# The first attention's back part over two steps, and the maximum's fp16 parts on VectorE

**Profiler page.** How to read it: one execution, slowest core, us unless ns; L and a number is a source line. 1 busy time by engine, 2 the same in 40 slices (tenths; PEclk the granted TensorE clock), 3 DMA queues, 4 the chain that set the end, 5 groups by cost and what they waited for, 6 DMA issues and landing times. The chain is left out here.

```text
span 1650.4 us, 35595 instructions
## 1 busy us (share of the span) xinstructions
PE 1339.3 (81%) x13578; PEld 920.0 (56%) x13578; DVE 1044.2 (63%) x2600; ACT 775.3 (47%) x1427; POOL 674.3 (41%) x1211
## 2 busy tenths in 40 slices
PE   3777789889988987788877987789777988997674
PEld 1455456556655654466545755466544666665552
DVE  3455566676657775776757775676767676656353
ACT  2334345645645455455545555446545555533131
POOL 3433323432642345333553345333553444443431
PEclk9976689999989999999999999999999999898555
DMA  5100001000000000010000100001000100100000
GB/s 134 43 7 7 8 8 31 8 1 14 1 8 13 20 7 8 8 32 8 1 8 14 26 7 8 8 14 25 2 1 8 26 1 7 26 1 14 18 2 13
DMA packets 43289, 24.63 MB, mean 15 GB/s; under 512 B 23408, under 2 KB 42992, under 8 KB 43120
## 3 DMA queue, kind: packets, MB, share of 16 engines
q1 hardware_dynamic: 40704, 21.43, 5.0%
q10 hardware_dynamic: 2416, 0.91, 0.2%
HBM read 20.24 MB, written 2.10 MB: 14 GB/s over the span
## 5 line engine op out<-in xcount | busy, mean ns | idle before, releaser
L868 ACT ACTIVATE P<-pR 120x512 f32<-120x512 f32 (+1 forms) x384 | 208.4, 594 | 297.8 <-PE pR L550 297.3
L1058 POOL TENSOR_TENSOR rstd<-ve,half 128x1 f32<-128x1 f32 x96 | 54.8, 571 | 521.9 <-DVE ve L1315 521.9
L1226 DVE TENSOR_TENSOR sc<-pR,mask 128x480 f32<-128x480 f32 x256 | 155.8, 650 | 117.9 <-PE pR L519 56.4
L1236 DVE TENSOR_REDUCE smax<-sc 128x8 f32<-128x960 f32 (+1 forms) x192 | 224.9, 1172 | 3.5 <-DVE dcol L1443 0.4
L653 PE MATMUL pY<-w,ffn_buf 128*128 128x128 f32 (+1 forms) x1536 | 215.8, 284 | 10.4 <-DVE ffn_buf L1391 10.4
L653 PEld LDWEIGHTS pY<-w,ffn_buf 128*128 128x128 f32 (+1 forms) x1536 | 192.8, 195 | 22.2 <-issue 15.1
L997 POOL TENSOR_SCALAR split<-qk 128x128 f16<-128x128 f32 (+1 forms) x288 | 89.9, 337 | 194.2 <-ACT vaug L843 141.1
L853 ACT ACTIVATE splitT<-pM 128x1024 f16<-128x1024 f16 x96 | 98.3, 1024 | 100.5 <-PE pM L490 99.9
L1226 DVE TENSOR_TENSOR sc<-pR,causal 128x512 f32<-128x512 f32 x128 | 82.2, 684 | 99.4 <-POOL Pq L1035 59.1
L563 PE MATMUL pO<-P,vaug 120*32 120x128 f32 (+1 forms) x3072 | 122.9, 309 | 4.3 <-ACT P L868 4.1
L563 PEld LDWEIGHTS pO<-P,vaug 120*32 120x32 f32 (+1 forms) x3072 | 90.9, 123 | 46.3 <-issue 32.0
(11 more groups left out here) (258 smaller groups left out, 2956.2 us busy)
## 6 DMA issues: line engine op xcount, KB each, us to landing
mask_twice<-in_mask SPq DMA_DIRECT2D x32, 120.0 KB, 3.1
x0T<-in_xT SPq DMA_DIRECT2D x8, 256.0 KB, 2.8
x<-in_x SPq DMA_DIRECT2D x8, 256.0 KB, 2.9
out<-yout SPq DMA_DIRECT2D x8, 256.0 KB, 2.5
ctxBT<-in_ctxT SPq DMA_DIRECT2D x8, 240.0 KB, 2.8
ctxET<-in_ctxT SPq DMA_DIRECT2D x8, 240.0 KB, 2.8
mask<-in_mask SPq DMA_DIRECT2D x8, 240.0 KB, 3.0
ffn_buf<-in_w SPq DMA_DIRECT2D x1, 1408.0 KB, 8.2
```

The source lines that it names most:

```text
L868: act.activation(P[0:mw(st), j, :, :], bank_of("T", k, j)[0:mw(st), :].rearrange("p (g c) -> p g c", g=NQ), ACT.Exp).then_inc(s_exp, 1)
L1226: dve.tensor_tensor(sc[:, j, :, 0:m], bank_of("S", k, j)[:, 0:NQ * m].rearrange("p (g c) -> p g c", g=NQ), mask.unsqueeze(1).to_broadcast( ...
L1236: dve.tensor_reduce(smax[:, u % 2, js, :], sc[:, js, :, 0:mw(st)], AX.X, ALU.max).then_inc(s_max, 1)
```

**Old kernel.**

| what | us |
|---|---|
| median of 3 runs (lowest, highest) | 1650.03 (1646.59, 1651.75) |
| the profiled execution: time, span | 1652.2, 1650.4 |
| busy: TensorE, VectorE, ScalarE, GpSimd | 1339.3, 1044.2, 775.3, 674.3 |
| a step from one score split to the next on TensorE, with B's back part in it (606.67 to 619.94) | 13.3 |
| `smax` on VectorE, 192 times, mean | 1.172 |
| `rz` (128x16) on VectorE, reciprocal and product with `mix`, mean | 0.251, 0.235 |
| the four operations of `shift` on GpSimd, mean | 0.334, 0.278, 0.219, 0.314 |

**Computes.**

```python
x = _layernorm(x + _L0_attn_ref(x, ...))   # A: first attention, 16 heads of 8
x = _layernorm(x + _L0_xattn_ref(x, ctx))  # B: cross attention, 120 keys
x = _layernorm(x + _L0_ffn_ref(x, ...))    # C: 8 experts of 352, top 2
x = _layernorm(x + _L1_attn_ref(x, ...))   # D: agent attention
x = _layernorm(x + _L1_xattn_ref(x, ctx))  # E: cross attention
x = _layernorm(x + _L1_ffn_ref(x, ...))    # F: fp8 product
```

```python
att_t = softmax(scores_t); out_t = att_t @ v           # causal
pcs = (att * exp(index_decays)).sum(axis=-2)           # by segment of 64
w = carried(pcs); w = w / (w.sum(-1) + 1e-5)
kv = einsum('bhrs,bshd,bshe->brhde', w, k, v)
out_lin = einsum('brlhd,brhde->bhrle', q, kv)
y = tw * out_t + (1 - tw) * out_lin
return y @ Wc.T
```

**Modification.** The back part of A now runs over two steps: values, transposes, carried sums and `vp` in the step of lag 3, then kv, linear part, transpose, output product and residual in the step of lag 4, in the bank pB in place of pO. In those steps all four expert chunks use pA. Semaphores of the tail are counted for A and for the others apart. The buffers `qk32`, `qT32` and `vaug` are 6 deep, not 4. The slots enter over three more steps in all (119), and the experts' units move with them. `shift` goes from GpSimd, at the start of the next step, to VectorE behind the second maximum, in three operations.

```diff
-DEEP = 4
+DEEP = 6
-ORDER = [("A", 0, 0), ("B", 0, 4), ("A", 1, 8), ("B", 1, 12), ("A", 2, 16), ("B", 2, 20)] + \
-    [(st, n, 24 + 12 * at + late) for at in range(5) for st, n, late in (("A", 3 + at, 0), ("E", at, 4), ("B", 3 + at, 8))] + \
-    [("E", 5, 84), ("E", 6, 93), ("E", 7, 102)]
+ORDER = [("A", 0, 0), ("B", 0, 5), ("A", 1, 9), ("B", 1, 14), ("A", 2, 18), ("B", 2, 23)] + \
+    [(st, n, 27 + 12 * at + late) for at in range(5) for st, n, late in (("A", 3 + at, 0), ("E", at, 4), ("B", 3 + at, 8))] + \
+    [("E", 5, 87), ("E", 6, 96), ("E", 7, 105)]
...
+def bank_of_product(t, x):
+
+    c = SLOT_AT.get(t - 4)
+    return 0 if c and c[0] == "A" else x % 2
...
+        def expert_bank_free(eng, what, n, c):
+
+            if BEFORE[what, n, c] is None:
+                return
+            what, n, c = BEFORE[what, n, c]
+            if what == "G":
+                eng.wait_ge(s_gelu, n * NC + (c + 1))
+            elif what == "V":
+                eng.wait_ge(s_h, n * NC + (c + 1))
+            else:
+                eng.wait_ge(s_res["A"], n * NB + (c + 1))
...
@@ TensorE, step @@
                 if g: scores_split(g)
+                if last: back_kv(c)
                 expert_gate(gates, 0)
...
                 if g: scores(g, 0)
+                if last: back_lin(c)
                 if v: back_oT(v)
...
-                if early: back_yT(v)
-                if v: back_pcs(v)
+                if v and not first: back_yT(v)
+                if last: back_yT(c)
+                if first: back_pcs(v)
...
-                if early: back_out(v)
-                if v: back_pcs_T(v)
+                if v and not first: back_out(v)
+                if last: back_out(c)
+                if first: back_pcs_T(v)
...
-                if v: back_kv(v)
-                if v: back_lin(v)
-                if v and not early: back_yT(v)
-                if v and not early: back_out(v)
...
@@ GpSimd, shift taken out of its step @@
-                pool.wait_ge(s_max, 2 * k + 2)
-                pool.wait_ge(s_splitT, k + 1)
-                pool.tensor_scalar(big, smax[:, u % 2], -1.0 / BIG, None, ALU.mult).then_inc(s_piece, 1)
-                pool.wait_ge(s_piece, k + 1)
-                pool.tensor_scalar(nbig[:], big, BIG, None, ALU.mult).then_inc(s_back, 1)
-                pool.wait_ge(s_back, k + 1)
-                pool.tensor_tensor(nrest[:], nbig[:], smax[:, u % 2], ALU.add).then_inc(s_rest, 1)
-                pool.wait_ge(s_rest, k + 1)
-                pool.tensor_scalar(small, nrest[:], -1.0 / SMALL, None, ALU.mult).then_inc(s_shift, 1)
...
@@ VectorE @@
+                dve.wait_ge(s_max, 2 * k + 2)
+                dve.wait_ge(s_splitT, k + 1)
+                dve.tensor_scalar(big, smax[:, u % 2], -1.0 / BIG, None, ALU.mult).then_inc(s_piece, 1)
+                dve.wait_ge(s_piece, k + 1)
+                dve.scalar_tensor_tensor(out=nrest[:], in0=big, scalar=BIG, in1=smax[:, u % 2], op0=ALU.mult, op1=ALU.add)\
+                    .then_inc(s_rest, 1)
+                dve.wait_ge(s_rest, k + 1)
+                dve.tensor_scalar(small, nrest[:], -1.0 / SMALL, None, ALU.mult).then_inc(s_shift, 1)
...
@@ VectorE, step @@
                 if GATES.get(t - 1): expert_weigh(rest, 1)
+                if last: back_kvm(c)
                 expert_hidden(alone, 0)
...
                 if g: scores(g, 0)
+                if last: back_ylin(c)
                 if v: back_y(v)
...
-                if early: back_res(v)
-                if v: back_vp(v)
+                if v and not first: back_res(v)
+                if last: back_res(c)
+                if first: back_vp(v)
...
-                if v: back_kvm(v)
-                if v: back_ylin(v)
-                if v and not early: back_res(v)
                 if g: maxima(g, 1)
+                if g: shift(g)
```

More of the change, by code:

```diff
@@ L56, in expert_units @@
     return gates, values
[L59 to L63, removed]
+HALVES = [[(32 + 12 * at + 2 * unit, False) for unit in range(6)] for at in range(4)]
+UNITS = [[(14, False), (16, False), (18, True), (19, True), (20, True), (21, False)],
+         [(23, False), (25, False), (27, True), (28, True), (29, True), (30, False)]] + HALVES + \
+    [[(80, False), (82, False), (84, False), (86, True), (87, True), (88, True)],
+     [(92, True), (93, True), (94, True), (95, True), (96, True), (97, True)]]
 GATES, VALUES = expert_units()
@@ L67 @@
 W = [IN["E", n] + 7 for n in range(NG)]
-XT = [(X[n] - 1, 0) if n == 2 else (X[n] - 2, 2) for n in range(NG)]
 def misc_products():
@@ L75, in misc_products @@
         x, y, w = X[n], Y[n], W[n]
-        for place, entry in ((XT[n], ("xT", 0, n)), ((x - 1, XT[n][0] - x + 2), ("router", 0, n)),
+        for place, entry in (((x - 2, 2), ("xT", 0, n)), ((x - 1, 0), ("router", 0, n)),
                              ((y + 1, 1), ("agent", 1, n)), ((y + 1, 2), ("agent", 2, n)),
@@ L101, with expert_bank_uses @@
 SLOTS = list(SLOT_AT.values())
+def bank_of_product(t, x):
+    c = SLOT_AT.get(t - 4)
+    return 0 if c and c[0] == "A" else x % 2
+def expert_bank_uses():
+    uses = []
+    for t in range(T_END):
+        c = SLOT_AT.get(t - 4)
+        uses += [(1, "C", c[2], c[1])] if c and c[0] == "A" else []
+        for what, unit in (("G", GATES.get(t)), ("V", VALUES.get(t))):
+            uses += [(bank_of_product(t, x), what, unit[0], 4 * unit[1] + x) for x in range(4)] if unit else []
+    return uses
+EXPERT_USES = expert_bank_uses()
+EXPERT_BANK = {use[1:]: use[0] for use in EXPERT_USES}
+BEFORE = {use[1:]: next((u[1:] for u in EXPERT_USES[:at][::-1] if u[0] == use[0]), None)
+          for at, use in enumerate(EXPERT_USES)}
 END = {(st, n): k for st, b, n, k, u in SLOTS if b == NB - 1}
@@ L219, in decoder @@
         smax = sb("smax", [128, 2, NJ, NQ])
-        nbig = sb("nbig", [128, NJ, NQ])
         nrest = sb("nrest", [128, NJ, NQ])
@@ L235, in decoder @@
         ylin = sb("ylin", [128, 128])
-        yT = sb("yT", [128, 128])
+        yT, yT_A = sb("yT", [128, 128]), sb("yT_A", [128, 128])
         res = sb("res", [128, 2, 128])
@@ L287, in decoder @@
         s_rz, s_rzt, s_yo = sem("s_rz"), sem("s_rzt"), sem("s_yo")
-        s_rl, s_pcs, s_vp, s_kv, s_kvm, s_lin, s_lin_ev = (sem(n) for n in (
-            "s_rl", "s_pcs", "s_vp", "s_kv", "s_kvm", "s_lin", "s_lin_ev"))
+        s_rl, s_pcs, s_vp, s_kv, s_kvm, s_rsum, s_lin, s_lin_ev, s_ylin = (sem(n) for n in (
+            "s_rl", "s_pcs", "s_vp", "s_kv", "s_kvm", "s_rsum", "s_lin", "s_lin_ev", "s_ylin"))
         s_y = sem("s_y")
-        s_yT, s_yT_ev, s_proj_out = sem("s_yT"), sem("s_yT_ev"), sem("s_proj_out")
-        s_res, s_resb, s_stat, s_mv, s_ve, s_rstd = (sem(n) for n in ("s_res", "s_resb", "s_stat", "s_mv", "s_ve", "s_rstd"))
+        s_yT, s_yT_ev, s_proj_out, s_res, s_stat, s_mv, s_ve, s_rstd = (
+            {st: sem(n + st) for st in "AX"}
+            for n in ("s_yT", "s_yT_ev", "s_proj_out", "s_res", "s_stat", "s_mv", "s_ve", "s_rstd"))
+        s_resb = sem("s_resb")
         s_ln = {"A": sem("s_lnA"), "B": sem("s_lnB"), "E": sem("s_lnE")}
@@ L337, in bank_free, with expert_bank, qkv_free, kind @@
                     eng.wait_ge(s_ddve, DDVE * n + {2: 1, 3: 3, 5: 7, 6: 8, 7: 9, 9: 13, 10: 14, 11: 18}[part])
+        def expert_bank(what, n, c):
+            return (pA, pB)[EXPERT_BANK[what, n, c]]
+        def expert_bank_free(eng, what, n, c):
[8 more added lines that the diff above has]
+                eng.wait_ge(s_res["A"], n * NB + (c + 1))
+        def qkv_free(eng, k):
+            reach(eng, s_pv, k - DEEP + 1)
+            reach(eng, s_lin, a_slots(k - DEEP + 1))
+        def kind(st):
+            return "A" if st == "A" else "X"
+        def count(slot):
+            return a_slots(slot[3]) + 1 if slot[0] == "A" else cross_slots(slot[3]) + 1
         def heads(t):
@@ L559, in values @@
                 pe.wait_ge(s_proj_ev, 2 * k + 2)
-                reach(pe, s_res, k)
+                reach(pe, s_res["X"], cross_slots(k))
+                reach(pe, s_vp, 2 * a_slots(k))
                 for g in range(NQ):
@@ L598, in back_kv @@
                 st, b, n, k, u = slot
-                if st != "A":
-                    return
                 pe.wait_ge(s_vp, 2 * (n * NB + (b + 1)))
-                pe.matmul(pO[:, 0:128], qk32[0:SEG, u % DEEP, 1, :], vp[:], start=True, stop=True)
-                pe.matmul(pO[SEG:128, 128:128 + H], ones[0:SEG, 0:SEG], pcs[:], start=True, stop=True).then_inc(s_kv, 1)
+                expert_bank_free(pe, "C", n, b)
+                pe.matmul(pB[:, 0:128], qk32[0:SEG, u % DEEP, 1, :], vp[:], start=True, stop=True)
+                pe.matmul(pB[SEG:128, 128:128 + H], ones[0:SEG, 0:SEG], pcs[:], start=True, stop=True).then_inc(s_kv, 1)
             def back_lin(slot):
                 st, b, n, k, u = slot
[L607 to L610, removed]
+                pe.wait_ge(s_kvm, n * NB + (b + 1))
+                pe.wait_ge(s_rsum, n * NB + (b + 1))
```

(105 more changed lines are left out.)

**Outcome.** Faster: a run takes 1.1% less time than it did.

The changed kernel took 1632.32 us (median of 4 runs, 1625.72 to 1635.59), the kernel before 1649.17 us beside it: a ratio of 0.9893, 95% interval 0.9856 to 0.9929. It is about 17 us faster, not 70. The profiled execution took 1625.7 us, with a granted TensorE clock of 0.887 over its span (0.897 before).

A forecast was written before the change was run, and what follows sets the result against it. No engine was taken as full where the change acts; TensorE waits on a late VectorE, then becomes the limit. -96 + 24 + 8 + 4 = -60, a little more from earlier queries: 1650 - 70 = 1580 us, between 1540 and 1622.

The forecast's parts named there:

- 8 us for the work that VectorE gains: On VectorE: some 0.75 us of added work in each of 96 slots, mostly in its gaps, charged as 8 us.
- its way to the other side: In pA, chunks wait for readers behind kvm and three VectorE operations; TensorE held 3 us a step, 1675 us; slower: 0.05.
- a gain of 3 us for each slot of A: In 32 steps with A's back part: about 3 of 3.5 us from two VectorE waits (2.0 + 1.5), 96 us won.
- the shared bank: In steps with A's tail: expert chunks that must share pA cost perhaps 4 us.
- the 1.5 us taken off Pq's path: On GpSimd: four operations on the maximum stand ahead of Pq for nearly 1.5 us; the change removes this.
- The three steps more: In the filling of the pipeline: three added steps at an estimated 8 us each, 24 us.
- The last 10 us of the forecast: Beyond the net -60: a little more gain from other attentions' earlier queries, making it 1650 - 70.

**Why the prediction was wrong.**

The forecast was 1580 us, 70 us less; measured were 1632 us, 17 us less. The direction was right, the size was not, and the step that failed is one term of the sum: 8 us for the work that VectorE gains, 0.75 us a slot and "mostly in its gaps". Set beside the kernel that leaves this work on GpSimd, the three operations cost 34 us, and one added wait in the changed kernel gave 42 us back, of a miss of 52.

**The main cause: VectorE's three operations on the maximum run into GpSimd's Pq (the scores of A less the maximum, for the carried sums).** The forecast took its 0.75 us a slot from rows of other 16-column operations, as if each would take 0.25 us whenever it ran; the three took 1.49 us a slot. The second maximum frees both engines at once: VectorE starts its three operations and GpSimd starts Pq, 1.89 us long. The middle operation, which reads two tensors in SBUF, did not move on while Pq ran: it took 182 ns at the median, 836 ns on average, up to 4.23 us. With one more wait, so that Pq starts behind the three operations, the average fell to 291 ns and the kernel took 1590 us, 42 us less than the change as it was made and inside the range of 1540 to 1622 us. With the three operations given back to GpSimd, ahead of Pq as before, it took 1598 us. With the three operations on VectorE and nothing else changed, it took 1653 us beside 1651 before.

**Why 2 us of blocked time weigh so much.** VectorE takes its instructions in order, so kvm (the first product of A's tail, read from its bank) and the reading of an expert chunk stand behind the blocked operation. In the steps that hold A's tail the chunks share pA, and the next may not start before the last is read. In one such step the operation took 2.85 us, since it waited through Pq and through GpSimd's next operation, and TensorE stood 2.23 us before a chunk. As that wait ended, the granted clock fell to 0.50, 1.2 GHz, for 10.2 us, and matmuls of 512 columns took 0.61 to 0.63 us, not 0.38. With Pq behind the operations the same step kept a granted clock of 1.00, which is 2.4 GHz, and took 15.56 us in place of 20.75. So the price was paid less in waiting than in slower matmuls, for which the forecast had no term: over 48 steady steps TensorE stood idle 96 us with and without the added wait, but was busy 639.2 us without it, at a granted clock of 0.94, and 619.1 us with it, at 0.97. And it was paid in few places: the eight steps in which the operation waited through two operations of GpSimd are together 28.1 us longer without the added wait, as much as the two profiled executions are apart. No run separates the clock's part from the stall's.

The forecast had named this chain as its way to the other side (kvm and the three operations ahead of the readers of pA, 3 us in each step with a tail and no gain left, 1675 us), without seeing that the operations would be slow themselves. The gain was not lost whole, and the chain bit in few steps only.

**Step by step.** The forecast counted a gain of 3 us for each slot of A, before the costs, from two waits of VectorE, and both did shrink in the changed kernel: the wait for A's output product from 63.0 to 12.1 us, that of the causal sums for Pq from 59.1 to 7.5 us. With the back part over two steps, and the maximum's parts left on GpSimd, the four steady rounds of 12 steps (from the 35th score split, with which TensorE opens a step, to the 83rd) took 718.4 us, and in the kernel before 750.3: 8.0 us a round, 2.0 us for each slot of A, with the price of the shared bank already in it. The move of the three operations to VectorE alone took the wait for Pq to 6.8 us and won nothing, so the 1.5 us taken off Pq's path are not shown to be worth anything by themselves.

The three steps more were charged with 24 us. Up to the 27th score split, where all three lie, the kernel with the two steps alone took 436.4 us and the kernel before 448.4; three rounds at 8.0 us would have won 24, so by this rough estimate the three steps, with the experts' units that moved beside them, cost 12 us.

The shared bank was charged with 4 us. With all chunks in pA in all steps, 138 chunks more than in the change (68 gates and 70 values), the kernel took 57 us more, 0.41 us a chunk. Most of that lies at the start and the end of the kernel: in the 48 steady steps 64 chunks more cost 15.1 us, 0.24 us each. The change itself moved 54 chunks to pA; at these two prices, an estimate, they cost 13 to 22 us.

Put together: 52 us were won by the two steps alone, after the price of the three steps and the bank (1650.6 - 1598.4), and the three operations on VectorE, as ordered, took 34 of them back. By the estimates above the two steps won 77 to 86 us before these costs, where the forecast had 96. The last 10 us of the forecast, for earlier queries of the other attentions, are shown by no run. Whether these three operations are worth anything over GpSimd's four once Pq waits for them is open: 0.9636 (0.9598 to 0.9674) against 0.9679 (0.9644 to 0.9714).

**What to carry to other kernels.**

When an operation moves from GpSimd to VectorE, look at what GpSimd starts at the same release, and what it starts after that: the move frees GpSimd's next operation too. Here that one was long and read SBUF, and the short operation with two SBUF inputs waited it out, at times with the one behind it, and all of VectorE's list stood behind. Order the short one first with a semaphore; here that one wait was worth 42 us. And price a bank that becomes shared by the read that must come between two writes: here 0.2 to 0.4 us a chunk. Compare TensorE's busy time too, not its idle time alone: here the added wait took 20.1 us off the busy time of the steady steps, at a granted clock of 0.97 in place of 0.94, and nothing off the idle time.

**What the runs showed of the hardware.**

A small operation of VectorE on SBUF can be held up for the whole of a GpSimd operation. In the changed kernel the middle of the three operations, `nrest` (two inputs in SBUF), started 27 times during Pq, and each time it lasted until 0.03 us behind Pq's end or later, and Pq itself took 1.892 to 1.897 us in all 32 cases: the one that came first lost nothing. The first of the three, `split<-smax`, with one input, took 0.38 to 1.43 us, not 0.20, in 24 of the 27 cases in which it started while GpSimd worked. Not slowed in any case were sums that read one operand from PSUM (138 of the masked and causal sums started while GpSimd worked) and the maximum over SBUF (44 of them). Counted in these three are starts with over 0.1 us of GpSimd's operation still to run.

The page "SBUF — State Buffer" of the Trainium skill, section "Who interferes with whom", says that a VectorE instruction with two SBUF inputs contends with a GpSimd instruction that reads SBUF, that the one that comes first has the shared ports for its whole length, and that `tensor_reduce` does not contend on this chip. The trace agrees: 27 of 27 slow against none of 44.

Not expected at all was that the waiting operation can miss its turn. In 14 of the 27 cases GpSimd's next operation started some 0.03 us before Pq ended. In eight of these `nrest` waited through that one too: seven times 2.85 us, through Pq and `gTl`, the low part of the experts' input, and once, at the start of the kernel, 4.23 us, through Pq and a weight's conversion. In the other six the next operation was an addition of f32 tensors; `nrest` ended with Pq, and it was the third operation, behind it, that waited, 1.21 to 1.23 us. What decides between the two is open.
